# Result rows loaded in eight parts per tile and late expert weights in 24 loads, in a one-core vision-transformer layer

### What is the reference?

```python
tidx, tw = _route(xf, router_w, correction_bias)   # 8 of 64 experts for each of 2052 tokens, with weights
combine = zeros((T, E)).at[arange(T)[:, None], tidx].add(tw)
def body(acc, ew):                                  # ew: up_w[e] (256x128), down_w[e] (128x256), combine[:, e]
    wu, wd, c = ew
    return (acc + c[:, None] * (relu2(xf @ wu) @ wd), None)
routed, _ = scan(body, zeros_like(xf), (up_w, down_w, combine.T))
shared = relu2(xf @ shared_up_w) @ shared_down_w
h = h + routed + shared
```

### What was edited?

`load_sums(t)` for the tiles summed inside the loop is replaced by eight loads of 128 KB, one per choice j, each issued right behind the row load of one page. They start one body later than the whole load did, and part (t, j) waits until the same part of tile t-1 is summed. The semaphores are now one per choice. The last tile of the loop (11) has its eight parts issued behind the last row load. The late experts' weights are loaded two experts at a time, behind 24 row loads, instead of four at a time behind twelve.

```diff
--- before.py
+++ after.py
@@ -1566,7 +1566,7 @@
         r = xc0[:, (2 + WB) * D:(2 + WB) * D + 2 * P].rearrange("p (u n) -> p u n", u=2)
         IN_LOOP = NTI // 2 // UB
         LATE = NX - 24
-        LQ = 4
+        LQ = 2
         FIRST = NX - LATE
         late_at = [0]
 
@@ -1593,19 +1593,20 @@
 
         w_of = wres[:, :].rearrange("p (e n) -> p e n", n=WC)
 
-        names = """shared_in early_in late_in sup_ps srelu_sb shid_sb sdown_ps sacc_sb ecol_sb table_ps table_sb
+        names = """shared_in weights_in sup_ps srelu_sb shid_sb sdown_ps sacc_sb ecol_sb table_ps table_sb
             xt_ps xgt_sb wst_sb up_ps relu_sb hid_sb2 down_ps y_sb2 yacc_sb""".split()
-        (shared_in, early_in, late_in, sup_ps, srelu_sb, shid_sb, sdown_ps, sacc_sb, ecol_sb, table_ps, table_sb,
+        (shared_in, weights_in, sup_ps, srelu_sb, shid_sb, sdown_ps, sacc_sb, ecol_sb, table_ps, table_sb,
          xt_ps, xgt_sb, wst_sb, up_ps, relu_sb, hid_sb, down_ps, y_sb, yacc_sb) = (sem(n) for n in names)
         xg_in = [sem(f"xg_in{k}") for k in range(UB)]
         y_out = [sem(f"y_out{k}") for k in range(UB)]
-        y_in = [sem(f"y_in{k}") for k in range(2 + NT - IN_LOOP)]
+        y_in = [sem(f"y_in{k}") for k in range(TOPK)]
+        y_rest_in = h2_in
         out_done = sem("out_done")
 
         BL, BR, BU, BT = (2, 3, 4, 5), 6, 2, 7
 
         def landed(t):
-            return (y_in[t % 2], 16 * (t // 2 + 1)) if t < IN_LOOP else (y_in[2 + t - IN_LOOP], 16)
+            return y_rest_in[t - IN_LOOP], 3 * 16
 
         def cols_of(t):
             return slice(P * t, P * t + rows[t])
@@ -1641,8 +1642,8 @@
                 sp.dma_start(w_of[:, (a + FIRST) % NX:(z - 1 + FIRST) % NX + 1, DC * I:WC], down_w[a:z].rearrange("e i d -> i e d")).then_inc(landed, 16)
 
             for a in range(0, LATE, 8):
-                load_up(a, a + 8, early_in)
-                load_down(a, a + 8, early_in)
+                load_up(a, a + 8, weights_in)
+                load_down(a, a + 8, weights_in)
 
             sp.wait_ge(xc_sb, 2 * (NT - 1) + 1)
             sp.wait_ge(id_sb, NT + 1)
@@ -1679,18 +1680,28 @@
                     load_rows(k * UB + u, u)
                     if parts < 2 * (NX - LATE) // LQ:
                         a = LATE + LQ * (parts // 2)
-                        (load_up, load_down)[parts % 2](a, a + LQ, late_in)
+                        (load_up, load_down)[parts % 2](a, a + LQ, weights_in)
                         parts += 1
             with sp.Fori(1 + LATE_BODIES, HALF) as k:
                 load_body(k)
-            for k in range(HALF, NB):
-                load_body(k)
-                t = k - HALF
-                if t == 0:
-                    sp.wait_ge(table_sb, 1)
-                if t >= 2:
-                    sp.wait_ge(yacc_sb, TOPK * (t - 1))
-                load_sums(t)
+            def load_sum_part(t, j):
+                sp.dma_start(yin(t)[:, D * j:D * (j + 1)],
+                             ys[P * TOPK * t:P * TOPK * (t + 1), :].rearrange("(p j) d -> p j d", j=TOPK)[:, j, :]
+                             ).then_inc(y_in[j], 16)
+
+            load_body(HALF)
+            sp.wait_ge(table_sb, 1)
+            for k in range(HALF + 1, NB):
+                t = k - HALF - 1
+                for u in range(UB):
+                    sp.wait_ge(y_out[u], k * 16)
+                    load_rows(k * UB + u, u)
+                    if t:
+                        sp.wait_ge(yacc_sb, TOPK * (t - 1) + u + 1)
+                    load_sum_part(t, u)
+            for j in range(TOPK):
+                sp.wait_ge(yacc_sb, TOPK * (IN_LOOP - 2) + j + 1)
+                load_sum_part(IN_LOOP - 1, j)
             sp.wait_ge(wst_sb, NTI)
             for u in range(UB):
                 sp.wait_ge(y_out[u], 16 * NB)
@@ -1808,14 +1819,14 @@
 
             act.wait_ge(table_sb, 1)
             act.wait_ge(sdown_ps, NT)
-            act.wait_ge(early_in, 16 * 2 * (LATE // 8))
+            act.wait_ge(weights_in, 16 * 2 * (LATE // 8))
             for i in range(3):
                 stage(i, i)
             rectify(0, 0)
             body(0, True, False)
             with act.Fori(1, LATE // UB - 1) as k:
                 body(k, False, False)
-            act.wait_ge(late_in, 16 * 2 * ((NX - LATE) // LQ))
+            act.wait_ge(weights_in, 16 * 2 * (LATE // 8) + 16 * 2 * ((NX - LATE) // LQ))
             with act.Fori(LATE // UB - 1, NB - 1) as k:
                 body(k, False, False)
             body(NB - 1, False, True)
@@ -1895,7 +1906,9 @@
                 m = rows[t]
                 if j:
                     dve.wait_ge(yacc_sb, TOPK * t + j)
-                else:
+                if t < IN_LOOP:
+                    dve.wait_ge(y_in[j], 16 * (t + 1))
+                elif j == 0:
                     dve.wait_ge(*landed(t))
                 nc.vector.scalar_tensor_tensor(out=acc[0:m, t, :], in0=yin(t)[0:m, D * j:D * (j + 1)],
                                                scalar=w8[0:m, t, j:j + 1], in1=acc[0:m, t, :], op0=ALU.mult,
```

### What does the profiler show before the change?

One profiled execution on the slowest core, in us unless ns is written; L12 is line 12 of the kernel. 1 busy time (PEld: TensorE's weight loads), 2 busy tenths in 40 slices (PEclk: granted clock), 3 DMA queues, 4 the chain that ended last, 5 costly groups with the idle time before them and its releaser, 6 DMA issues. The chain is left out here.

```text
span 1291.4 us, 22795 instructions
## 1 busy us (share of the span) xinstructions
PE 1034.6 (80%) x6216; PEld 749.7 (58%) x6216; DVE 842.3 (65%) x2345; ACT 739.0 (57%) x2217; POOL 420.2 (33%) x427
## 2 busy tenths in 40 slices
PE   5898888899989899888887675467868999778870
PEld 5647654686555677545664453335546777666660
DVE  3326986766876677868898997373543444556666
ACT  2146766666566666565665773234546777666660
POOL 1000110110120011201203671577745666555560
PEclk8799998899989989998798676768979999989995
DMA  9186435843357424376123230495367566666555
GB/s 213 64 293 233 135 104 182 280 150 118 118 166 257 142 82 138 116 264 232 53 67 118 93 127 17 154 379 183 111 217 223 161 170 188 203 212 204 163 166 196
DMA packets 160005, 215.99 MB, mean 167 GB/s; under 512 B 33662, under 2 KB 113157, under 8 KB 157858
## 3 DMA queue, kind: packets, MB, share of 16 engines
q1 hardware_dynamic: 142210, 178.09, 43.7%
q0 software_dynamic: 15392, 34.72, 7.2%
q10 hardware_dynamic: 2312, 2.10, 0.5%
HBM read 111.95 MB, written 111.23 MB: 173 GB/s over the span
## 5 line engine op out<-in xcount | busy, mean ns | idle before, releaser
L989 ACT ACTIVATE pr<-ps,negm 128x128 f32<-128x128 f32 (+3 forms) x512 | 266.0, 526 | 217.6 <-DVE negm L1247 216.1
L1247 DVE TENSOR_REDUCE negm<-ps 128x2 f32<-128x256 f32 (+3 forms) x256 | 208.9, 816 | 70.3 <-PE ps L1464 69.1
L1729 POOL DMA_INDIRECT y_rows<-dual x192 | 189.8, 988 | 132.3 <-ACT dual L1793 68.6
L1462 PE MATMUL ps<-k,q 128*128 128x128 f32 (+3 forms) x512 | 187.7, 426 | 36.4 <-ACT pr L989 26.9
L812 POOL TENSOR_TENSOR ysq<-y 128x512 f32<-128x512 f32 (+1 forms) x20 | 20.7, 1037 | 522.3 <-DVE y L1177 522.3
L1784 ACT COPY dual<-wres 128x512 f32 x192 | 119.0, 620 | 68.3 <-issue 57.8
L1256 DVE SCALAR_TENSOR_TENSOR pr<-pr,coef 128x128 f32<-128x128 f32 (+3 forms) x256 | 149.6, 585 | 2.3
L1462 PEld LDWEIGHTS ps<-k,q 128*128 128x128 f32 x512 | 109.9, 216 | 65.5 <-ACT pr L989 44.9
L2023 PE MATMUL ps<-dual 128*128 128x256 f32 x384 | 127.1, 414 | 13.9 <-DVE dual L1891 12.1
L1474 PE MATMUL ps<-ident,pr 128*128 128x128 f32 x640 | 126.2, 299 | 5.2 <-ACT att_t L979 3.3
L979 ACT COPY att_t<-ps 128x128 f32<-128x128 f32 (+3 forms) x256 | 111.6, 436 | 32.6 <-PE ps L1490 17.7
(11 more groups left out here) (278 smaller groups left out, 1824.8 us busy)
## 6 DMA issues: line engine op xcount, KB each, us to landing
x_pages<-empty_row SPq DMA_DIRECT2D x48, 544.0 KB, 4.5
dual<-x_pages SPq DMA_DIRECT2D x192, 128.5 KB
head_scratch<-qs SPq DMA_DIRECT2D x32, 512.0 KB, 4.3
head_scratch<-ks SPq DMA_DIRECT2D x32, 512.0 KB, 4.6
q<-head_scratch SPq DMA_DIRECT2D x128, 128.0 KB, 2.8
k<-head_scratch SPq DMA_DIRECT2D x64, 256.0 KB, 3.5
dual<-y_rows SPq DMA_DIRECT2D x12, 1024.0 KB, 5.3
dual<-in_x_dram SPq DMA_DIRECT2D x4, 2048.0 KB, 10.9
```

The costliest lines, as they stand in the source:

```text
L989: e = nc.scalar.activation(pr[:, n % 2, m, po[i]:po[i] + nk], score_view(i)[:, m, :], ACT.Exp, bias=negm[:, n % 2, i, m:m + 1], accum_out= ...
L1247: nc.vector.tensor_reduce(negm[:, n % 2, i, :], score_view(i), AX_X, ALU.max, negate=True).then_inc(max_sb, 1)
L1462: nc.tensor.matmul(dst[:, m, :], q4[:, n % QB, m, P * i:P * (i + 1)], k4[:, n % QB, 0:nk], start=True, stop=False)
L1729: nc.gpsimd.indirect_dma_start(ys[:, :], bass.IndirectOffsetOnAxis(xg[:, u, IDW:IDW + 1].bitcast(U32), 0), y[:, i % WB, :], None, bounds_c ...
```

### How long did it take before?

| what | value |
|---|---|
| median of 3 runs | 1292.64 us (1290.97 to 1295.49) |
| the profiled execution | 1293.18 us, span 1291.4 us |
| busy share of the span: PE, DVE, ACT, POOL | 80%, 65%, 57%, 33% |
| mean granted TensorE clock | 0.893 of full speed |
| DMA over the span | 215.99 MB, mean 167 GB/s |
| page loop, by its scatters | 949.3 to 1261.4 us |

### What was predicted before the run?

The prediction took GpSimd's scatter chain, 1.43 us a page, as the floor, with DMA lumps costing time above it. 1292.6 - 15 (second half) - 5 (early stretch) = 1272.6, so 1273 us, between 1262 and 1288 us.

### Did it help?

Change in run time: -1.5%.

The changed kernel takes 1272.80 us in the median of four runs (1270.96 to 1278.89) against 1291.81 us of the kernel before (1289.85 to 1295.49, four runs). The ratio is 0.9853 with a 95% interval of 0.9831 to 0.9876: 19.0 us less. The profiled execution took 1270.96 us, its span is 1269.2 us.

The account below looks back on a forecast made before the run.

Parts of the forecast that it names:

- The floor: Page loop where only row loads and scatters use DMA: 1.43 us a page, GpSimd as pace-maker, about the least reachable.
- The second half, 15 us of the 25 above the floor: Last 96 pages, with result-row loads: 162 us against 137 at 1.43 us a page; about 1.53 expected, 147 us.
- the estimated 0.81: DMA share in the second half: a page moves 384 KB instead of 256 KB, so 54% becomes 81%, under capacity.
- the early stretch, 5 us: 950 to 990 us, twelve 512 KB weight loads, 10 us lost: spreading over 24 pages gives back about half.
- The tail: After the last scatter: stays as before, since tile 11's sums fit ahead of the final five loads.
- The way to end slower: Parts land late, VectorE holds back transposed rows: 0.15 us more on 96 pages, no gains, 1307 us; slower 0.07.

### Why was the prediction right?

**The main cause.** The changed kernel took 1272.8 us instead of 1291.8, and 16.7 us of the gain lie in the second half of the page loop. One load of 1 MB per body of eight pages held up the reuse of the page buffers; spread in eight loads of 128 KB it no longer does. With the eight-part loads alone, and the weights as before, pages 96 to 191 took 146.9 us instead of 163.6, and the kernel ran at 0.987 of the time before. With the same 1 MB in two 512 KB loads four pages apart these pages took 149.2 us and the kernel 1275.8 us; with the two issued one right behind the other they took 178.9 us and the kernel 1305.5 us. Only the second load's place, and with it the semaphore that it counts on, differs between the two. With the weight loads alone changed the kernel was not told from no change (ratio 0.998).

**The floor.** The prediction took 1.43 us a page as the least that the loop can reach, read from the stretch without result-row loads. It held: with these loads left out of the loop the last 96 pages took 135.4 us, 1.43 us a page, and the kernel 1262.9 us. VectorE's adds, which stayed in, cost nothing that can be seen.

**The second half, 15 us of the 25 above the floor.** The prediction put 1.53 us a page against the floor of 1.43 because the DMA engines would be fuller. Measured were 16.7 us less, 1.55 us a page. The direction and the cause hold, but no working stood behind the 0.10 us, so that its size came out is in part luck. The even loads still cost 11.5 us over the floor: scatters land after 3.2 us in the median with them and after 2.4 without. The DMA share between 1110 and 1230 us was 0.72, below the estimated 0.81. That estimate took each scatter for 128 KB and kept the floor's pace; in these 120 us the scatters' queue moved 4.71 MB for 78 scatters, 60 KB each. A page's unused places are not written: 2052 tokens with 8 choices each are 16416 rows in 192 pages of 128.

**The loop through the eight buffers.** A page's buffer is free when its scatter has landed. In the kernel before a slow body ran through a scatter of 6.35 us, a row load of 2.11 and about 6.6 us of matmuls and scatter issues until the next such scatter: 15.1 us for eight pages, where the floor is 11.4. The changed kernel has 3.4 to 3.6 us for each of the two transfers on its chain. There is a second, shorter loop, which the prediction didn't name: the results leave from four buffers, each filled again only when its scatter has landed. Between 1100 and 1240 us ScalarE waited for such a scatter for 10.9 us in 8 times before, and 0.2 us in one after; TensorE's matmuls waited for page rows for 21.7 us before and 14.2 after. Both loops are stretched by the same late scatters, and no run tells their shares apart.

**The clock.** Part of the slow body is TensorE's clock: after TensorE had stood still 2.4 us for the rows, the granted clock was 0.50 between 1208 and 1210 us, and the three matmul steps took 0.67, 0.85 and 0.87 us instead of 0.47, 0.45 and 0.45 one body later, 1.0 us more in sum. From scatter 96 to scatter 191 the granted clock was 0.95 in the mean before and 1.00 after, and TensorE was busy for 127.5 us before and 122.7 after with the same matmuls; so at most some 5 of the 16.7 us came by the clock. It was 1.00 with the two halves apart and 0.88 with the two in a row, with TensorE busy for 121.6 and 137.6 us; so at most some 16 of the 29.7 us between these two kernels came by it. The clock fell behind stalls that the lump had caused, and the prediction had no term for it. By the Trainium skill, "TensorE: Matmul & The Clock Gate", section "Part 1: The HAM clock gate (the 'warmup' mystery)", there are two levels, 1.2 and 2.4 GHz; 0.45 us against 0.85 and 0.87 us for the same steps agree.

**The step that missed: the early stretch, 5 us.** It was taken that spreading the twelve weight loads over 24 pages gives back half of the 10 us lost there. The profiles show 2.6 us (the first 96 pages took 148.5 us before and 145.9 after). With the weight loads alone changed, they took 146.0 us; with the weight loads as before and only the result rows split, they took 147.3 us. So the gain is between 1 and 3 us. With the weight loads alone changed the ratio of the whole kernel was 0.998 (0.995 to 1.001), not told from no change. The DMA engines stayed nearly full (share 0.84 before, 0.86 after, between 950 and 990 us), and the stretch grew longer: of 3.2 us gained 24 pages after the first, 1.5 us were left after 48. The term was taken at least about twice too large; the second half brought 1.7 us more than forecast, so the predicted 1273 us lay on the measured 1272.8 us partly because two errors cancelled.

**The tail** after the last scatter stayed, as predicted: 30.0 us before, 29.8 us after.

**The way to end slower** was that VectorE would wait for the parts, which start one body later. It did not happen: no wait of VectorE for result rows is seen before the tail. Another way, which the prediction didn't name, was seen when each tile's eight loads were issued in a row behind the last page's row load: they occupy SyncE for 3.8 us ahead of the next row load, and that kernel took 1311.2 us.

**What stays open.** Two 512 KB loads in a row are slower than one of 1 MB (1305.5 against 1294.0 us). They stand behind the first page's row load of a body instead of the last page's, and this position was not tried with a single load. Their granted clock was lower too (0.88 against 0.93). How the cost of a lump divides between the eight page buffers, the four result buffers and the clock is not measured by itself.

### What carries over to other kernels?

Where buffers are reused through a write that must land and a load behind it, work out the loop (landing + load + compute until the next write) and compare it with buffers times the pace of the limiting engine. Only what is left between the two can absorb a bulk transfer on the same DMA engines; here 512 KB at a time nearly fitted and 1 MB did not. Spread bulk transfers behind the small urgent ones, but singly: small loads issued in a row cost the issuing engine's time ahead of the next urgent one.

### What did the runs show of the hardware?

In the chains of waits, a 512 KB transfer issued ahead of a 128 KB row load on the same queue let the row load land in 3.9 to 4.8 us and left the scatters of the other queue at a median of 2.5 us (2.4 with no such transfers at all); eight even 128 KB loads gave about 3.5 us for row loads and 3.2 us for scatters. The even spread delays the scatters more in the median, and still ends 2.3 us ahead over 95 pages. Loads of 128 KB, 512 KB and 1 MB all took 0.42 or 0.43 us of SyncE's time to issue in the median, against 0.33 us for a row load: here the cost was by issue, not by bytes. After a stall of 2.4 us TensorE's granted clock went to 0.50, and the three matmul steps of a page took 2.4 us instead of 1.4.
